# Reordering the test of an adjacency remainder and the split of the second pair's input tiles in a graph attention kernel

## The diff under test

TensorE's list of the first product: the first pass of the third tile and the product with ones move ahead of the lo passes of the first two tiles, and the register read moves ahead of the last tile's two passes. VectorE's list: the remainder of adj squared is tested before the first remainder of x, the remainders of x tiles 1 to 3 follow the reduced sum. In the second pair, GpSimd makes the remainder of x tile 1 and VectorE that of x tile 3, which was the other way round; and VectorE rounds all four chunks of the language weight ahead of its remainders of x tiles 2 and 3. No work is added or taken away.

```diff
--- before.py
+++ after.py
@@ -359,7 +359,7 @@
                                     pattern=[[0, J], [-1, P]], channel_multiplier=1).then_inc(ident_made, 1)
             for b in range(PAIR):
                 first_factors(b)
-            x1_lo(3)
+            x1_lo(1)
             for c in (2, 3):
                 pool.wait_ge(wl_hi[c], 1)
                 lo(wl_s[1][:, c], wl_raw[:, c], wl_s[0][:, c]).then_inc(wl_split[c], 1)
@@ -757,15 +757,14 @@
             dve.wait_ge(mix_made, 2)
             nc.vector.tensor_copy(mix_s[0][:], mix_w[:]).then_inc(mix_made, 1)
             dve.wait_ge(mix_made, 3)
-            x0_lo(0)
             lo(mix_s[1][:], mix_w[:], mix_s[0][:]).then_inc(mix_made, 1)
             dve.wait_ge(mix_made, 4)
             nc.vector.tensor_reduce(mix_lo_max[:], mix_s[1][:].bitcast(F32), op=ALU.max, axis=AX_X,
                                     apply_absolute_value=True).then_inc(mix_lo_top, 1)
-            x0_lo(1)
+            x0_lo(0)
             dve.wait_ge(mix_lo_summed, 1)
             nc.vector.reduce_sum(mix_lo_sum[:], bank[LO_SUM][:, 0:J], axis=AX_X).then_inc(mix_lo_known, 1)
-            for t in range(J, T):
+            for t in range(1, T):
                 x0_lo(t)
             dve.wait_ge(bias_spread, 1)
             for t in range(T):
@@ -779,13 +778,11 @@
             x1_lo(0)
             h0_of(2)
             h0_of(3)
-            x1_lo(1)
-            wl_hi_of(0)
-            wl_hi_of(1)
+            for c in range(C):
+                wl_hi_of(c)
             x1_lo(2)
+            x1_lo(3)
             wl_lo_of(0)
-            wl_hi_of(2)
-            wl_hi_of(3)
             ht_lo(0, 0)
             wl_lo_of(1)
             for c in range(1, C):
@@ -946,19 +943,20 @@
                     pe.wait_ge(x0_hi, j + 1)
                     for t in range(J):
                         mix_pass(0, t, 0, 0, j, start=(j == 0))
+                pe.wait_ge(x0_hi, J + 1)
+                mix_pass(0, J, 0, 0, 0, start=True)
+                pe.wait_ge(ones_made, 1)
+                pe.wait_ge(mix_lo_top, 1)
+                nc.tensor.matmul(bank[LO_SUM][:, 0:J], ones[:], mix_lo_max[:], start=True, stop=True).then_inc(mix_lo_summed, 1)
+                pe.wait_ge(x0_hi, T)
+                mix_pass(0, J, 0, 0, 1)
                 pe.wait_ge(x0_split[0], 1)
                 for t in range(J):
                     mix_pass(0, t, 0, 1, 0)
-                for j in range(J):
-                    pe.wait_ge(x0_hi, J + j + 1)
-                    mix_pass(0, J, 0, 0, j, start=(j == 0))
-                pe.wait_ge(ones_made, 1)
-                pe.wait_ge(mix_lo_top, 1)
-                nc.tensor.matmul(bank[LO_SUM][:, 0:J], ones[:], mix_lo_max[:], start=True, stop=True).then_inc(mix_lo_summed, 1)
                 pe.wait_ge(mix_lo_known, 1)
+                mix_has_lo = pe.value_load(mix_lo_sum[0:1, 0:1].bitcast(I32))
                 for j in range(J):
                     mix_pass(0, T - 1, 0, 0, j, start=(j == 0))
-                mix_has_lo = pe.value_load(mix_lo_sum[0:1, 0:1].bitcast(I32))
                 with pe.If(mix_has_lo != 0):
                     for t in range(T):
                         for j in range(J):
```

## The program it belongs to

```python
def reference(x, adj, bias, W_lang, W_grav, W_V, W_O, gate_logit, log_sigma):
    # x: (32, 256, 512), adj: (256, 256) of zeros and ones
    W = adj * adj
    x = layernorm(x + einsum('bnf,nm->bmf', x, W) + bias)
    h = x
    z_l = einsum('bnd,ed->bne', h, W_lang)
    z_g = einsum('bnd,ed->bne', h, W_grav)
    v   = einsum('bnd,ed->bne', h, W_V)
    A_l = relu(cosine similarities of z_l) * not_eye
    A_g = exp(-squared distances of z_g / (2 sigma^2)) * not_eye
    K   = w_l * row_stochastic(A_l * adj) + (1 - w_l) * row_stochastic(A_g * adj)
    y   = einsum('bnd,ed->bne', einsum('bnm,bmd->bnd', K, v), W_O)
    return layernorm(x + y)
```

## Where the time went without the edit

| | |
|---|---|
| time, median of 3 runs | 133.79 us (133.62 to 150.07) |
| time of the profiled execution | 133.49 us |
| span of the profiled execution, slowest core | 131.8 us |
| spans of the cores | 131.0 to 131.8 us |
| PE busy | 125.4 us (95%) |
| PEld busy | 101.9 us (77%) |
| DVE busy | 84.7 us (64%) |
| ACT busy | 58.9 us (45%) |
| POOL busy | 35.9 us (27%) |
| DMA | 9.04 MB, mean 69 GB/s |
| mean granted TensorE clock of the slowest core | 0.991 |
| chain that ended last | PE 95%, DVE 2% |

### One profiled run, no edit

The page is one execution under the profiler, slowest core; times in us unless marked ns, Lnnn a source line. Parts: engine busy times, 40 slices in busy tenths (PEclk is TensorE's granted clock), DMA queues, the critical chain, the costliest instruction groups (busy, mean ns, idle before and its releaser), DMA issues.

```text
span 131.8 us, 1726 instructions; the slowest of 8 cores (131.0 to 131.8 us)
## 1 busy us (share of the span) xinstructions
PE 125.4 (95%) x596; PEld 101.9 (77%) x596; DVE 84.7 (64%) x232; ACT 58.9 (45%) x108; POOL 35.9 (27%) x55
## 2 busy tenths in 40 slices
PE   7999999999999999999999999999999999999940
PEld 7645657887888888888898888888889888888930
DVE  1139597999993052675446387228367989989692
ACT  2107178999111761363154341136434641736810
POOL 2000026399999100040081000000004250015620
PEclk9999999999999999999999999999999999999996
DMA  3999999200000000000300000000000000000844
GB/s 91 213 310 331 345 316 320 71 0 0 2 0 0 5 0 0 0 3 0 80 0 5 0 0 0 0 0 0 0 5 2 2 0 0 0 0 18 300 164 159
DMA packets 5377, 9.04 MB, mean 69 GB/s; under 512 B 884, under 2 KB 1140, under 8 KB 5368
## 3 DMA queue, kind: packets, MB, share of 16 engines
q1 hardware_dynamic: 5360, 8.92, 21.6%
q10 hardware_dynamic: 8, 0.01, 0.1%
HBM read 6.82 MB, written 2.10 MB: 68 GB/s over the span
## 4 chain that ended last, share of the span: by engine, by line
PE 95%; DVE 2%; issue 0%; POOLq 0%; POOL 0%
PE bank L909 56%; PE bank L922 8%; PE bank L939 6%; PE bank L1028 6%; PE bank L1029 4%; PE bank L1051 4%; PE bank L917 3%; PE bank L1021 2%; PE bank L1008 1%; PE bank L1002 1%; PE bank L928 1%; PE bank L931 1%; PE bank L934 1%; DVE last_stats L738 0%; POOLq L43 0%
## 5 line engine op out<-in xcount | busy, mean ns | idle before, releaser
L578 DVE SCALAR_TENSOR_TENSOR zg_t<-zg_t,bank 128x512 fp32r<-128x512 f32 x8 | 5.4, 688 | 14.8 <-ACT zg_t L430 14.8
L332 POOL TENSOR_TENSOR r_l<-guarded,minus_half 128x4 f32<-128x4 f32 x2 | 2.0, 1024 | 43.0 <-DVE guarded L666 43.0
L922 PE MATMUL bank<-aff,y 128*128 128x512 f32 x24 | 11.5, 629 | 0.0
L430 ACT ACTIVATE zl_t<-bank 128x512 fp32r<-128x512 f32 x8 | 4.8, 601 | 13.6 <-PE bank L909 13.6
L575 DVE TENSOR_TENSOR v_lo<-bank,v_hi 128x512 fp32r<-128x512 f32 (+1 forms) x9 | 5.7, 630 | 8.0 <-ACT v_hi L397 8.0
L397 ACT ACTIVATE v_hi<-bank 128x512 fp32r<-128x512 f32 (+1 forms) x9 | 4.9, 549 | 11.7 <-PE bank L909 11.7
L430 ACT ACTIVATE zg_t<-bank 128x512 fp32r<-128x512 f32 x8 | 4.7, 595 | 9.8 <-PE bank L909 9.8
L922 PEld LDWEIGHTS bank<-aff,y 128*128 128x128 f32 x24 | 4.8, 206 | 5.4 <-issue 5.3
L578 DVE SCALAR_TENSOR_TENSOR zl_t<-zl_t,bank 128x512 fp32r<-128x512 f32 x8 | 5.3, 685 | 5.4 <-ACT zl_t L430 5.4
L909 PE MATMUL bank<-v_hi,k_t_hi 128*128 128x512 f32 (+1 forms) x20 | 7.3, 367 | 0.0
L909 PE MATMUL bank<-wvo_hi,x_hi 128*128 128x512 f32 (+1 forms) x20 | 7.0, 352 | 0.0
(11 more groups left out here) (180 smaller groups left out, 364.2 us busy)
## 6 DMA issues: line engine op xcount, KB each, us to landing
y<-w_v SPq DMA_DIRECT2D x4, 256.0 KB, 6.0
aff<-w_o_t SPq DMA_DIRECT2D x4, 256.0 KB, 6.4
x_raw<-x SPq DMA_DIRECT2D x4, 256.0 KB, 7.2
h<-w_lang_t SPq DMA_DIRECT2D x2, 512.0 KB, 11.5
x_raw<-w_grav_t SPq DMA_DIRECT2D x2, 512.0 KB, 7.8
out<-y SPq DMA_DIRECT2D x4, 256.0 KB, 2.1
out<-mixed SPq DMA_DIRECT2D x4, 256.0 KB, 2.6
k_nm<-x SPq DMA_DIRECT2D x1, 512.0 KB, 8.4
```

Source lines behind the costliest of these rows:

```text
L430: nc.scalar.activation(z[:, e, :, 0], bank[where[k][e]].rearrange("p (b n) -> p b n", b=PAIR), ACT.Identity, scale=0.5).then_inc(made, 1)
L578: return nc.vector.scalar_tensor_tensor(dst, hi_part.bitcast(F32), -2.0, double, ALU.mult, ALU.add)
L922: nc.tensor.matmul(bank[WVO[c]][:], wv_raw[:, v, P * c:P * c + P], wo_raw[:, v], start=(v == 0), stop=False)
```

## Forecast, written ahead of the run

TensorE, busy 95% of the span, was taken to bound the kernel. First product 0.5 us gained, second-product stall 0.3 us lost, earlier language remainders 0.2 us back: 0.4 us gained, so 133.4 us, range 132.6 to 134.2 us.

## Timing with the edit

Run time went up by 6.2%.

The changed kernel is slower: the ratio to the kernel before is 1.062 (95% interval 1.058 to 1.067). Its two undisturbed runs took 141.97 and 142.04 us, against 133.62 and 133.79 us before.

What follows compares the result with a forecast made beforehand.

Steps and rivals of the forecast that it cites:

- the term for GpSimd's language remainders: Second product: language remainders on GpSimd, ending at 30.90 us before, come over a microsecond earlier, giving 0.2 us back.
- The way to a slower kernel: Second product: GpSimd held up throughout VectorE's casts and remainders, tile 1 after 27.5 us, TensorE stalls 1.5 us or more: about 134.8 us.
- the stall of 0.3 us: Second product: allowance for TensorE waiting on GpSimd's remainder of x tile 1, slowed beside VectorE's four casts and two remainders.
- 0.5 us were forecast for the first product: First product: moved test removes TensorE's 0.25 us wait; last two passes start near 16.0 instead of 16.6 us; 0.5 us gained.
- the forecast gain of 0.4 us: Whole kernel: 0.5 - 0.3 + 0.2 = 0.4 us, kept to the end because TensorE has hardly another wait.

## Afterwards

### Why the prediction was wrong

**The main cause of the loss.** GpSimd's remainders of the language weight's chunks 2 and 3, and behind them those of the gravity weight, started at 25.42 instead of 27.46 us (core 0), while VectorE had four subtractions with both inputs in SBUF ahead of it, on the path to TensorE. VectorE's four took 3.48 us (two), 2.85 and 2.24 us where 0.64 to 0.69 us each is their free length, as if each waited for one of GpSimd's. With GpSimd's language remainders held back until VectorE had made its last one of that weight, and nothing else changed, the kernel took 133.87 us instead of 142: the whole loss was gone.

**The sum, on core 0.** VectorE's chain up to the last `h_t_lo` grew by 0.97 us (the affine steps of `h`), 2.20 us (x tiles 2 and 3: 3.48 against 1.28 us unblocked), 2.16 us (2.85 against 0.69) and 1.04 us (2.24 against 1.20): 6.4 us, and it ended 6.6 us later, at 36.41 instead of 29.84 us. TensorE's projection by the language weight could not end before it. TensorE, which had stood still for most of 29.9 to 32.5 us and again for 1.5 us before 35.3 us, worked at a granted clock of 0.50 from 33 to 39 us, passes 0.43 instead of 0.23 us apart: from the end of VectorE's last `h_t_lo` to the end of the span went 103.2 us, against 101.5 us before. Kept busy with products of zeros in those waits it stayed at 1.00, that rest took 101.0 us, and the median span fell from 139.1 to 137.0 us. So of the 7.65 us of median span that were lost (131.45 to 139.1), 2.1 us go with the clock. The other 5.5 us are put down to VectorE's delay, less what the moved test gives and what slack there was; these parts weren't measured one by one.

**The step that failed** is the term for GpSimd's language remainders: they were to come over a microsecond earlier, "0.2 us back". They did come earlier, by 2.0 us, and that was no gain: the loss of 7.65 us of median span came from it, as it went when they were held back. The prediction asked only who waits for GpSimd's result. It didn't ask whom GpSimd's work stops. Row for row the hint was there: in the kernel before, one language remainder of VectorE took 1.20 us and the other 0.69 us, both beside GpSimd, and I read only GpSimd's length (2.83 against 1.26 us) as the mark of a contention, with GpSimd as the one who pays.

**The way to a slower kernel** that the prediction named had the wrong loser as well: GpSimd held up by VectorE, the remainder of x tile 1 late, TensorE stalled for 1.5 us. GpSimd made it in 1.50 us and ended at 24.06 us, before the first of the second product's passes at 24.80 us; the stall of 0.3 us that the sum allowed there didn't come. Instead this subtraction held VectorE's affine steps up by 0.97 us, a cost that the sum didn't have.

**The clock was no term of the sum.** Without it the loss would have been about a quarter smaller (2.1 of 7.65 us), but the kernel, 139.54 us with TensorE kept busy, still far outside the range of 132.6 to 134.2 us.

**The moved test came out as forecast.** 0.5 us were forecast for the first product; with the test moved alone the kernel took 133.22 us against 133.79 (ratio 0.9964, 0.995 to 0.998). In the changed kernel it is still in: the swap and the casts without it gave a median span of 139.75 us, with it 139.1, though on few cores and with ranges that overlap. The swap takes such a gain back, as it lengthens VectorE's affine steps (134.41 us alone): with the collision held off, the changed kernel took 133.87 us, no less than the kernel before, so the forecast gain of 0.4 us would not have come even then.

**Neither half alone.** With the swap alone the kernel took 134.41 us, with the casts ahead alone 133.86 us; with both, and the test left, the median span was 139.75 us, 8.2 us above the kernel before. Before, two things kept GpSimd off: x tile 3, which it got only when ScalarE had rounded it near 25 us and in which it then waited for VectorE (2.84 us), and the casts of chunks 2 and 3, which came late. The swap removed the first, the move of the casts the second. Only with both gone had GpSimd its language remainders free at 25.4 us.

**One instruction at a time.** The Trainium skill, "SBUF — State Buffer", section "Who interferes with whom", says that VectorE and GpSimd share one pair of ports as an exclusive lock held for a whole instruction, that a VectorE instruction with two SBUF inputs contends with a GpSimd one that reads SBUF, and that one with at most one SBUF input, outside the two-port modes, doesn't. The traces agree: `wl_lo` at 2.85 us is its own 0.69 and about 2.2 us, most of one of the gravity weight's subtractions (2.4 us each), while `h_t_lo` out of PSUM stays at 0.68 us beside the same GpSimd work. VectorE's affine step of `h` has one tensor in SBUF as its input and was lengthened all the same (1.97 against 1.00 us for two); whether it runs in a two-port mode no run here shows. The section also says that whoever issues first gets the lock. The start times here don't bear that out as they stand: with the casts alone GpSimd's x tile 3 starts at 25.51 us in the record, VectorE's x tile 2 at 25.89 us, and VectorE's is done first, in 0.68 us.

**What stays open** is why VectorE went through several such instructions in a row in one order of work (GpSimd waiting 1.6 us), and in the other gave way to GpSimd after each. In both orders GpSimd's row starts ahead of VectorE's first subtraction, while VectorE's last cast still runs: by 0.38 us with the casts alone (core 6), where VectorE went first, and by 0.18 us in the changed kernel (core 0), where it had to wait. Each pattern is the same, within 0.04 us in each of VectorE's lengths, on every undisturbed core of its trace; the rule behind them wasn't isolated. So that the two engines take turns is read from the lengths; what the runs show is that the loss comes and goes with GpSimd's early start.

### What to carry to other kernels

Before work of GpSimd is made ready earlier, look at what VectorE does in that window: each subtraction with two SBUF inputs on VectorE's critical path can be lengthened by most of a GpSimd instruction (here by up to 2.2 of 2.4 us), and an affine step was too, so off-path work on GpSimd should be gated behind VectorE's last critical one, as the single added wait did here. The longer the GpSimd instruction (2.4 us for 128x1024 against 1.26 for 128x512), the longer the block. And where TensorE must wait for some microseconds anyway, harmless products in the gap can give time back behind it: they saved 2.1 us here.

### What the runs showed of the hardware

- Contention of VectorE and GpSimd hides in busy time: VectorE was 100% busy from 25 to 31 us with 12 instructions before and with 6 after. The mean length by operation shows it, the busy share doesn't.
- It can fall on either engine. The same pair, 128x512 subtractions of GpSimd and of VectorE from SBUF, took 2.84 us on GpSimd and 0.68 us on VectorE in one order of work, and about 1.55 us on GpSimd and 1.74 us on VectorE in another; beside GpSimd's 128x1024 subtractions VectorE's took 2.24 and 2.85 us.
- After a wait of 2.6 us TensorE's granted clock fell to 0.50 (on core 0 at 33.0 us, half a microsecond after it had work again and before the second wait, of 1.5 us) and stayed there for more than 6 us; products of zeros in float32 were enough to hold it at 1.00.
